# Butterfly on 128 partitions, a fifth weight staging buffer, and another order of the first loads

## The edit

The first butterfly level mixes the two halves of the 256 states. It is taken off W_b_state and put on W_c_rank, as four products and one sum on GpSimd (`wcrA`, `wcrB`); the seven other levels then work on both halves alike, which lie on 128 partitions x 128 elements in place of 64 x 256. W_b_state comes in two transfers with a semaphore of its own, so that the butterfly no longer waits for W_c_rank. A fifth staging buffer is added. Weight tiles 3 and 4 are issued when row tile 0 has landed. Row tile 1 is issued when weight tile 2 has landed, W_c_model after weight tile 4, row tile 2 after weight tile 5, and row tile 3 ahead of the second transpose. The product that makes the folded matrix (from W_c_model) comes after the fourth weight transpose in place of the third, and its copy out of PSUM one weight tile later on ScalarE.

```diff
-NS = 4
+NS = 5
...
             sync.wait_ge(w_ld[0], 16)
             uload(0)
+            sync.wait_ge(w_ld[2], 16)
             uload(1)
+            sync.wait_ge(w_ld[4 % NS], ring(4, NS))
             sync.dma_start(out=ub[3][0:64, :], in_=wcm_h).then_inc(wcm_ld, 16)
+            sync.wait_ge(w_ld[5 % NS], ring(5, NS))
             uload(2)
             transpose(0)
-            transpose(1)
             sync.wait_ge(a_pre, 6)
             uload(3)
+            transpose(1)
...
-            scalar.dma_start(out=wbsA[:], in_=wbs_h).then_inc(sm_ld, 16)
+            scalar.dma_start(out=wbsA[0:64, :], in_=wbs_h[:, 0:128]).then_inc(wbs_ld, 16)
+            scalar.dma_start(out=wbsA[64:128, :], in_=wbs_h[:, 128:256]).then_inc(wbs_ld, 16)
             scalar.dma_start(out=wcrS[:], in_=wcr_h.rearrange("(j p) n -> p j n", p=128)
-                             ).then_inc(sm_ld, 16)
+                             ).then_inc(wcr_ld, 16)
...
-                if oc == 5:
+                if oc == 6:
                     evict(6, wcm16[:], ffnps[:])
...
-            vector.wait_ge(sm_ld, 32)
+            vector.wait_ge(wbs_ld, 32)
             cur, nxt = wbsA, wbsB
-            for lvl in range(8):
+            for lvl in range(1, 8):
...
-            tensor.transpose(ffnps[0:128, 0:64], wbsA[:, 0:128], ident[0:64, 0:64])
-            tensor.transpose(ffnps[0:128, 64:128], wbsA[:, 128:256],
-                             ident[0:64, 0:64]).then_inc(p_pre, 1)
+            tensor.transpose(ffnps[:, 0:128], wbsB[:], ident[:]).then_inc(p_pre, 1)
             tensor.wait_ge(a_pre, 4)
+            tensor.wait_ge(g_wcr, 5)
...
-            wtile(2)
+            for oc in range(2, 4):
+                wtile(oc)
             tensor.wait_ge(a_pre, 5)
             tensor.wait_ge(wcm_ld, 16)
...
-            for oc in range(3, 10):
+            for oc in range(4, 10):
                 wtile(oc)
...
-            gpsimd.wait_ge(sm_ld, 32)
+            gpsimd.wait_ge(wbs_ld, 32)
             wload(0)
             wload(1)
             wload(2)
+            gpsimd.wait_ge(a_pre, 1)
+            gpsimd.wait_ge(wcr_ld, 16)
+            for i in range(2):
+                gpsimd.tensor_scalar(out=wcrA[:, i, :], in0=wcrS[:, 0, :], scalar1=arep[:, 2 * i:2 * i + 1],
+                                     scalar2=None, op0=ALU.mult).then_inc(g_wcr, 1)
+                gpsimd.tensor_scalar(out=wcrB[:, i, :], in0=wcrS[:, 1, :],
+                                     scalar1=arep[:, 2 * i + 1:2 * i + 2],
+                                     scalar2=None, op0=ALU.mult).then_inc(g_wcr, 1)
+            gpsimd.wait_ge(g_wcr, 4)
+            gpsimd.tensor_tensor(out=wcrA[:], in0=wcrA[:], in1=wcrB[:],
+                                 op=ALU.add).then_inc(g_wcr, 1)
+            gpsimd.wait_ge(u_ld[0], 16)
             wload(3)
+            wload(4)
```

More of the change, by code:

```diff
@@ L51, in build @@
         pes = ExitStack()
-        stg = [pes.enter_context(nc.sbuf_tensor(f"stg{i}", [128, D], F32)) for i in range(NS)]
+        stg = [pes.enter_context(nc.sbuf_tensor(f"stg{i}", [128, D], F32)) for i in range(NS - 1)]
         wq = pes.enter_context(nc.sbuf_tensor("wq", [128, 2, D], F16))
@@ L60, in build @@
         ub = [sb(f"ub{i}", [128, D]) for i in range(4)] + [uB4, uB5]
+        stg.append(sb(f"stg{NS - 1}", [128, D]))
         wT = sb("wT", [128, NT, D], F16)
@@ L79, in build @@
         abuf = sb("abuf", [1, 32])
-        arep = sb("arep", [64, 32])
-        wbsA = sb("wbsA", [64, 256])
-        wbsB = sb("wbsB", [64, 256])
+        arep = sb("arep", [128, 32])
+        wbsA = sb("wbsA", [128, 128])
+        wbsB = sb("wbsB", [128, 128])
         wbsT = sb("wbsT", [128, 2, 64])
         wcrS = sb("wcrS", [128, 2, 64])
+        wcrA = sb("wcrA", [128, 2, 64])
+        wcrB = sb("wcrB", [128, 2, 64])
         wsmT = sb("wsmT", [64, 128])
@@ L96, in build @@
         ab_ld = sem("ab_ld")
-        sm_ld = sem("sm_ld")
+        wbs_ld = sem("wbs_ld")
+        wcr_ld = sem("wcr_ld")
         wbr_ld = sem("wbr_ld")
@@ L140, in build @@
         g_iota = sem("g_iota")
+        g_wcr = sem("g_wcr")
         g_pow = sem("g_pow")
@@ L276, in silu @@
                                   func=ACT.Silu).then_inc(a_silu, 1)
-            evict(1, arep[:], ffnps[0:64, 0:32])
+            evict(1, arep[:], ffnps[:, 0:32])
             evict(2, drep[:], zps[:])
@@ L362, in _ @@
                 for j in range(2):
-                    vector.wait_ge(d_bf, 4 * lvl + 1 + j)
+                    vector.wait_ge(d_bf, 4 * lvl - 3 + j)
                     vector.scalar_tensor_tensor(out=vdst[:, :, j, :], in0=vsrc[:, :, 0, :],
@@ L367, in _ @@
                                                 op1=ALU.add).then_inc(d_bf, 1)
-                vector.wait_ge(d_bf, 4 * lvl + 4)
+                vector.wait_ge(d_bf, 4 * lvl)
                 cur, nxt = nxt, cur
@@ L541, in _ @@
             tensor.wait_ge(d_cst, 7)
-            tensor.matmul(ffnps[0:64, 0:32], ones32[0:1, 0:64], abuf[:],
+            tensor.matmul(ffnps[:, 0:32], ones32[0:1, :], abuf[:],
                           start=True, stop=True).then_inc(p_pre, 1)
@@ L555, in _ @@
                     mm.then_inc(p_pre, 1)
-            tensor.wait_ge(d_bf, 32)
+            tensor.wait_ge(d_bf, 28)
             tensor.wait_ge(a_pre, 3)
-            tensor.transpose(ffnps[0:128, 0:64], wbsA[:, 0:128], ident[0:64, 0:64])
-            tensor.transpose(ffnps[0:128, 64:128], wbsA[:, 128:256],
-                             ident[0:64, 0:64]).then_inc(p_pre, 1)
+            tensor.transpose(ffnps[:, 0:128], wbsB[:], ident[:]).then_inc(p_pre, 1)
             tensor.wait_ge(a_pre, 4)
+            tensor.wait_ge(g_wcr, 5)
             for k in range(2):
                 col = 512 + 64 * k
-                tensor.matmul(ffnps[0:64, col:col + 64], wcrS[:, 0, :], wbsT[:, 0, :],
+                tensor.matmul(ffnps[0:64, col:col + 64], wcrA[:, 0, :], wbsT[:, 0, :],
                               start=True, stop=False)
-                mm = tensor.matmul(ffnps[0:64, col:col + 64], wcrS[:, 1, :], wbsT[:, 1, :],
+                mm = tensor.matmul(ffnps[0:64, col:col + 64], wcrA[:, 1, :], wbsT[:, 1, :],
                                    start=False, stop=True)
```

## The program it belongs to

```python
x = u                                   # (8, 4096, 2048) float32
xn = layernorm(x)
state = xn @ W_b_rank @ W_b_state       # 2048 -> 64 -> 256
for lvl in range(8):                    # butterfly: state seen as (2,)*8
    state = tensordot(state, A_factors[lvl], axis=lvl)   # a 2x2 on one axis
s = state @ W_c_rank @ W_c_model + D_vec * xn            # 256 -> 64 -> 2048
w_q = round(weight / w_scale)           # rows of a 2048 x 2048 weight, 8 bit
x_q = round(xn / x_scale)               # rows of xn, 8 bit
g = silu((x_q @ w_q.T) * x_scale * w_scale + bias)
out = x + s * g
```

## Where the time went without the edit

| what | value |
|---|---|
| time, median of 3 runs | 581.17 us (580.29 to 582.46) |
| profiled execution, its own time | 580.9 us |
| its span, slowest core (6) | 579.3 us |
| spans of the 8 cores | 574.4 to 579.3 us |
| granted TensorE clock, mean of each core | 0.994 to 0.998 |
| busy: TensorE, VectorE, ScalarE, GpSimd | 90%, 84%, 65%, 11% |
| HBM read, written | 51.53 MB, 33.55 MB |
| chain that ended last, by engine | PE 72%, DVE 14%, issue 6%, DMA 5% |

### Profiler output for the unedited kernel

The page is one execution under the profiler, slowest core; times in us unless marked ns, Lnnn a source line. Parts: engine busy times, 40 slices in busy tenths (PEclk is TensorE's granted clock), DMA queues, the critical chain, the costliest instruction groups (busy, mean ns, idle before and its releaser), DMA issues.

```text
span 579.3 us, 8506 instructions; the slowest of 8 cores (574.4 to 579.3 us)
## 1 busy us (share of the span) xinstructions
PE 521.5 (90%) x2972; PEld 243.1 (42%) x2972; DVE 484.6 (84%) x539; ACT 376.2 (65%) x314; POOL 65.8 (11%) x86
## 2 busy tenths in 40 slices
PE   2363367999999999999999999999999999999995
PEld 0323344444444444444444444444444444444442
DVE  6768988999788888888888979797989898979566
ACT  3659869895785858575857676666666666765331
POOL 2011010111010101010101010100101010101000
PEclk9999999999999999999999999999999999999999
DMA  6999982549655554637474655567555555543113
GB/s 172 324 318 171 284 265 74 145 119 255 227 139 208 146 217 131 234 109 222 141 208 156 187 178 182 181 183 182 162 174 163 165 173 182 181 110 110 72 74 145
DMA packets 80971, 102.39 MB, mean 177 GB/s; under 512 B 70306, under 2 KB 70370, under 8 KB 70754
## 3 DMA queue, kind: packets, MB, share of 16 engines
q1 hardware_dynamic: 71680, 51.91, 35.2%
q0 software_dynamic: 6832, 49.29, 22.9%
q10 hardware_dynamic: 2418, 0.66, 0.5%
HBM read 51.53 MB, written 33.55 MB: 147 GB/s over the span
## 4 chain that ended last, share of the span: by engine, by line
PE 72%; DVE 14%; issue 6%; DMA 5%; ACT 2%; DVEq 0%; POOL 0%; ACTq 0%; SPq 0%; POOLq 0%
PE ffnps L628 67%; DVE wstat L373 4%; DMA stg<-Wff 3%; PE zps L610 3%; PE zps L592 2%; DVE stats L395 2%; DMA xT<-v 2%; DVE wT L390 1%; ACT wq L223 1%; DVE zs L452 1%; DVE y L432 1%; DMA wcrS<-Wcr 1%; DVE xn L440 1%; DVE ub L455 0%; DVE v L417 0%
## 5 line engine op out<-in xcount | busy, mean ns | idle before, releaser
L628 PE MATMUL ffnps<-wT,xT 128*128 128x512 f16 x2016 | 446.1, 380 | 0.0
L628 PEld LDWEIGHTS ffnps<-wT,xT 128*128 128x128 f16 x2016 | 193.6, 98 | 241.7 <-issue 15.8
L432 DVE SCALAR_TENSOR_TENSOR y<-ffnps,stats,brep 128x1024 f16<-128x1024 f32 x63 | 80.7, 1281 | 34.1 <-PE ffnps L628 34.0
L269 ACT ACTIVATE zs<-zps,stats 128x1024 f16<-128x1024 f32 x64 | 70.2, 1101 | 59.9 <-PE zps L610 51.6
L238 ACT ACTIVATE q<-ub 128x2048 f32<-128x2048 f32 x32 | 61.0, 1905 | 43.0 <-DVE stats L395 38.8
L254 ACT ACTIVATE xn<-v,stats 128x2048 f16<-128x2048 f16 x32 | 63.8, 1996 | 34.0 <-DVE zs L446 34.0
L455 DVE TENSOR_TENSOR ub<-zs,ub 128x2048 f32<-128x2048 f16 x31 | 71.1, 2293 | 3.2
L395 DVE TENSOR_REDUCE stats<-q 128x1 f32<-128x2048 f32 x32 | 72.8, 2276 | 0.0
L243 ACT ACTIVATE q<-ub,stats 128x2048 f32<-128x2048 f32 x32 | 64.0, 2001 | 2.6
L275 ACT ACTIVATE y<-y 128x2048 f16<-128x2048 f16 x31 | 59.1, 1905 | 1.1 <-DVE y L432 1.1
L578 PE MATMUL tps<-ident,wq 128*128 128x128 f16 x256 | 25.8, 281 | 35.4 <-DVE wq L384 31.3
(11 more groups left out here) (66 smaller groups left out, 202.4 us busy)
## 6 DMA issues: line engine op xcount, KB each, us to landing
ub<-u SPq DMA_DIRECT2D x32, 1024.0 KB, 5.5
out<-ub POOLq DMA_DIRECT2D x31, 1024.0 KB, 4.6
stg<-Wff POOLq DMA_DIRECT2D x16, 1024.0 KB, 11.0
wbrS<-Wbr ACTq DMA_DIRECT2D x1, 512.0 KB, 5.6
ub<-Wcm SPq DMA_DIRECT2D x1, 512.0 KB, 21.7
xT<-v SPq DMA_TRANSPOSE x32, 4.3
out<-ub SPq DMA_DIRECT2D x1, 512.0 KB, 2.7
out<-ub SPq DMA_DIRECT2D x2, 256.0 KB, 2.5
```

The lines of the kernel that those rows point to most:

```text
L269: scalar.activation(out=zs[:, c % 2, h * 1024:(h + 1) * 1024], in_=zps[:, (c % 2) * 1024:(c % 2 + 1) * 1024], func=ACT.Identity, scale=st( ...
L432: vector.scalar_tensor_tensor(out=y16[:, c % 2, h * 1024:(h + 1) * 1024], in0=ffnps[:, b * 1024:(b + 1) * 1024], scalar=st(c, XS), in1=bre ...
L628: mm = tensor.matmul(ffnps[:, (2 * b + k) * 512:(2 * b + k + 1) * 512], xT[:, c % NX, t, :], wT[:, t, (2 * h + k) * 512:(2 * h + k + 1) * ...
```

## Timing with the edit

Change in run time: +3.8%.

The changed kernel takes 602.69 us (median of 4 runs, 601.12 to 607.66) against 581.12 us before. The ratio is 1.0385, with a 95% interval of 1.0349 to 1.042: 3.9% slower, where 0.6% faster was forecast. The profiled execution took 601.12 us, and its cores' spans lie between 583.1 and 599.6 us, 15.7 us longer in the mean than before.

What follows compares the result with a forecast made beforehand. The start was taken as bound by transfers, with TensorE nearly full from 130 us. Gains of 2.2 and 1.6 us sum to 3.8, less about 0.3 for serial VectorE work: 3.5 us, so 577.7 us, range 574.3 to 581.8.

Steps and rivals of the forecast that it cites:

- the strongest way to the other side: Start: early row tile 3 delays transpose 1, weight tile 3 is held; some 3 us longer, 584.2 us; chance of slower 0.16.
- The gain of the first loads: First stretch, up to the fifth weight maximum: transfers moved behind the fifth weight tile, less thinner queues, gain 2.2 us.
- The 3 us: First stretch: amount given back because weight tiles 3 and 4, issued only when row tile 0 has landed, leave queues thin.
- The 5.2 us: First stretch: row tile 2 and W_c_model, 1.57 MB at 303 GB/s, now come behind the fifth weight tile.
- The gain of row tile 3: Around 82 to 86 us: issued ahead of the second transpose, it shortens waits of ScalarE and VectorE, counted as 1.6 us.
- The end follows the start nearly whole: From 130 us TensorE is busy 442.4 of 449.3 us, so the start's loss or gain reaches the end nearly whole.
- bought little: First stretch: the butterfly takes 8.9 us, but transfers bind, so a faster butterfly alone buys little.

## Review

### Why the prediction was wrong

**The main cause.** The second DMA transpose of a row tile met the last loads of weight tiles on the DMA engines and took 21.2 to 35.4 us to land, by core, in place of 7.6 to 15.1 us. TensorE waited 7.5 to 21.7 us for it, 15.4 us in the mean, where it had waited 1.3 us at most, and the other engines soon stood still behind it. The mean span of the cores grew by 15.7 us; on the slowest core the wait was 20.7 us, and the spans of the slowest cores differ by 20.3 us (599.6 against 579.3 us). With the loads of weight tiles 13 to 15 held until the transpose had landed, and nothing else altered, the changed kernel took 582.92 us in place of 602.69, the transpose landed in 10.3 to 14.2 us, and TensorE waited 0.5 us at most.

**What brought the two together.** It took several parts of the change. The load of row tile 3 put ahead of the transpose is one: with the transpose put back ahead the changed kernel took 588.56 us. But this order alone in the kernel before took 580.0 us, ratio 1.0001: there row tile 3 was issued 7.9 us ahead of the transpose, and in the traced execution it was out of the way in time. (In three of the ten executions of that kernel a single core came 5.7 to 16.6 us behind all others, for a reason that no trace shows.) In the changed kernel row tile 3 waits for the copy of W_c_model's product, which comes at 60.3 us, since W_c_model is loaded behind the fifth weight tile and the copy was moved one weight tile on; it was issued at 62.2 us, 3.3 us ahead of the transpose. The fifth staging buffer is a third part: with four buffers the mean wait was 4.4 us in place of 15.4 us over the cores, but 16.8 us on the worst one, and the time still 597.95 us.

**The step that failed.** The prediction's sum counted row tile 3 ahead of the second transpose as a gain of 1.6 us and put the delay of the transpose at nothing. It named this delay only as the strongest way to the other side, and priced it, together with the held weight tile 3, at some 3 us, with the 1.26 us that TensorE had waited before as its only row. It treated the transpose as a transfer that moves back by what stands in front of it. It did not ask which loads of another queue would then run beside it, though on that same core the transpose had already taken 15.1 us beside weight loads in the kernel before, where later ones landed in 4.3 us at best. The direction of this mechanism was seen; its size, 15.4 us in the mean and 20.7 us on the slowest core, was off by a factor of five to seven, and with it the sign of the whole.

**The gain of the first loads, forecast at 2.2 us, was a loss of 0.5 us.** The prediction counted 5.2 us for row tile 2 and W_c_model (1.57 MB at 303 GB/s), which now come behind the fifth weight tile, and gave 3 us back for weight tiles 3 and 4, which are issued only when row tile 0 has landed. The 3 us were right: with the weight loads held as above, the fifth maximum started at 35.8 us in the mean of the cores with that wait and at 32.8 us without it, and the ratio fell from 1.0034 to 0.9996. The 5.2 us were not. Most of row tile 2 had come behind the fifth weight tile already in the kernel before: when the fifth maximum started there, the queue of the row tiles and W_c_model had moved 2.66 to 3.00 MB, and 2.10 MB of that were row tiles 0 and 1. So 0.70 MB in the mean were moved out of the way, by estimate 2.3 us at the 303 GB/s, and the start without the wait leads by 2.5 us (32.8 against 35.4). With the wait, the changed kernel's fifth maximum started at 35.8 us.

**A term that was left out.** A later W_c_model is not free, which the prediction took it to be. Its product of 7.16 us on TensorE now stands ahead of the transposes of weight tiles 4 and 5, and VectorE waits for these: 1.1 to 2.7 us by core in the changed kernel, 2.1 to 3.2 us without the wait for row tile 0, and nothing before. By the eighth maximum the changed kernel is 2.4 us behind, and the kernel without the wait has lost its lead of 2.5 us: its time, 580.7 us, is that of the kernel before (ratio 0.9996). This price is read from the traces; no run put the product back.

**The gain of row tile 3, forecast at 1.6 us, is not shown.** With the weight loads held, the kernel took 582.92 us with row tile 3 first and 583.11 us with the transpose first, ratios 1.0034 and 1.0041 with intervals that overlap. ScalarE's wait of 2.85 us for row tile 3 in the kernel before was read from its slowest core; one other core waited 2.16 us for it, and six did not wait. From the first product that needs the second transpose to the first one on the folded matrix of W_c_model the slowest core took 29.9 us; the other seven took 28.7 to 29.1 us, and with row tile 3 first and the weights held it was 28.1 to 28.8 us. The wait was that of two cores, not the kernel's.

**What was right.** The end follows the start nearly whole: on the slowest cores the first product on the folded matrix of W_c_model came 20.4 us later and the span was 20.3 us longer. The butterfly became faster (about 7 us in place of 8.8) and bought little, since the first weight maximum then waited for its load.

**What stays open.** Why a transpose and weight loads slow each other this much was not settled. From 80 to 88 us the DMA engines moved 68 to 81 GB/s, and both kinds of transfer were late. The Trainium skill (DMA: Bandwidth & Descriptors, "Queues, rings and completion order") says that each DMA engine takes turns between its queues, packet by packet. The trace agrees that packets of both queues move in the same stretches. Taking turns alone does not say why so few bytes moved: from 80 to 84 us the packets took 2.12 times the time of the 16 engines for 81 GB/s, and from 84 to 88 us the engines were idle for most of the time (0.34) with both transfers still unfinished.

### What to carry to other kernels

When a load is moved in its queue, list the transfers of all other queues that will then be in flight, above all beside a DMA transpose whose result an engine waits for; the price is read from how long that transpose takes alone and beside the loads (here 4.3 us at best later on, and up to 15.1 us beside weight loads, in the kernel before), not from its present wait. A transfer whose start hangs on a product (here row tile 3 on W_c_model's buffer) moves with that product, so an order that left one kernel's time as it was (1.0001) took part in a loss of over 20 us in another. Before bytes are counted as moved out of the way, the profile is asked how many of them had in fact come first (here 0.70 of 1.57 MB). A wait of one core, and a difference between one core of each kernel, is checked on the other cores before it enters a sum.

### What the runs showed of the hardware that was not expected

A DMA transpose of 0.5 MB landed in 4.2 us at best (later ones of the changed kernel). The second one took, from issue to landing and by core, 7.6 to 15.1 us in the kernel before, 10.3 to 14.2 us behind row tile 3 with the last weight loads held, and 21.2 to 35.4 us behind row tile 3 beside these loads in the changed kernel; the weight tiles beside it slowed as well, 19.5 us on the slowest core against a median of 11.0 us before. The Trainium skill (Advanced Engine Details and Errata, "X-Bar Transpose (TRN2)") calls such transposes as fast as regular DMAs. In these kernels that does not hold beside other loads: the measurement decides.

The granted TensorE clock fell to 0.50, the lower of its two levels (1.2 GHz), in the changed kernel's slowest core from 62 us on, before the long wait began and while TensorE stood idle for 5.43 us. It was 0.50 as well from 64 to 80 us with the weight loads held, which took 582.92 us; so the clock is not what makes the difference between these two. The 16 transposes of one weight tile took 1.86 us there and 1.87 us in the kernel before at 80 us, at a granted clock of 1.00 (and 1.05 us there at 87 us, for a reason that was not settled). In the changed kernel the clock was back at 1.00 from 106 us on, after TensorE had taken up its work at 100 us.
